# A sparse-attention and expert block: the first tile's heads select by counting, and three pieces of work change places

**Profiler page.** The page is one execution under the profiler, slowest core; times in us unless marked ns, Lnnn a source line. Parts: engine busy times, 40 slices in busy tenths (PEclk is TensorE's granted clock), DMA queues, the critical chain, the costliest instruction groups (busy, mean ns, idle before and its releaser), DMA issues. The chain is left out here.

```text
span 4366.4 us, 72054 instructions
## 1 busy us (share of the span) xinstructions
PE 3215.2 (74%) x23376; PEld 2511.4 (58%) x23376; DVE 3321.2 (76%) x9003; ACT 2512.1 (58%) x5468; POOL 1544.9 (35%) x3759
## 2 busy tenths in 40 slices
PE   2368887778667778877766777788776678877787
PEld 1256665656545666655554665666564466656566
DVE  5877788896487788889468778888829778888861
ACT  1256667665246666776426666667723566666652
POOL 2254344431135433443114444433312543444220
PEclk8577778777767777777777777777776777777777
DMA  3000000000000000000000000000000000000000
GB/s 107 1 1 4 4 4 1 4 2 5 3 4 1 4 4 4 4 1 2 5 3 4 4 2 3 4 3 3 1 8 3 1 4 4 4 1 4 2 3 3
DMA packets 23915, 24.89 MB, mean 6 GB/s; under 512 B 6278, under 2 KB 22679, under 8 KB 23450
## 3 DMA queue, kind: packets, MB, share of 16 engines
q1 hardware_dynamic: 13198, 12.11, 0.9%
q10 hardware_dynamic: 10252, 7.38, 0.6%
HBM read 15.30 MB, written 4.19 MB: 4 GB/s over the span
## 5 line engine op out<-in xcount | busy, mean ns | idle before, releaser
L931 ACT ACTIVATE signs<-scores,limit 128x256 bf16<-128x256 f32 (+6 forms) x896 | 742.1, 828 | 484.9 <-POOL limit L1079 403.7
L1260 DVE MAX8 tops<-rest 128x8 f32<-128x256 f32 (+6 forms) x896 | 741.9, 828 | 31.4 <-DVE rest L1253 0.3
L939 ACT ACTIVATE probs<-ring 128x512 f32<-128x512 f32 (+3 forms) x768 | 375.6, 489 | 392.9 <-PE ring L690 363.8
L689 PE MATMUL ring<-qT,kT 128*128 128x128 bf16 x2304 | 407.7, 255 | 246.8 <-ACT qT L888 122.9
L1085 POOL TENSOR_SCALAR rank_at<-sums 128x1 f32<-128x1 f32 x448 | 98.2, 219 | 1226.7 <-ACT signs L931 1221.1
L689 PEld LDWEIGHTS ring<-qT,kT 128*128 128x128 bf16 x2304 | 269.5, 118 | 326.4 <-issue 183.0
L1209 DVE TENSOR_SCALAR_CACHE_REDUCE scores<-sring 128x512 f32<-128x512 f32 (+3 forms) x768 | 400.9, 544 | 41.2 <-PE sring L663 37.9
L690 PE MATMUL ring<-identb,drop 128*128 128x128 bf16 x2304 | 408.5, 255 | 0.0
L931 ACT ACTIVATE signs<-scores,first_limit 128x256 bf16<-128x256 f32 (+6 forms) x448 | 371.1, 828 | 53.6 <-ACT signs L931 1.6
L1253 DVE SCALAR_TENSOR_TENSOR rest<-scores,limit 128x256 f32<-128x256 f32 (+6 forms) x448 | 393.9, 879 | 10.3
L1082 POOL TENSOR_SCALAR limit<-sums,step_size,limit 128x1 f32<-128x1 f32 x448 | 228.2, 509 | 472.0 <-ACT signs L931 472.0
(11 more groups left out here) (200 smaller groups left out, 7419.7 us busy)
## 6 DMA issues: line engine op xcount, KB each, us to landing
w<-in_W ACTq DMA_DIRECT2D x2, 2048.0 KB, 11.1
X<-in_x SPq DMA_DIRECT2D x32, 128.0 KB, 2.0
out<-X SPq DMA_DIRECT2D x32, 128.0 KB, 1.7
down_rows<-in_W_con ACTq DMA_DIRECT2D x1, 1024.0 KB, 5.5
up_rows<-in_W_expT SPq DMA_DIRECT2D x1, 1024.0 KB, 11.0
w_qkv<-in_WqkvT SPq DMA_DIRECT2D x1, 768.0 KB
down_tree<-in_down_tree ACTq DMA_DIRECT2D x1, 512.0 KB
up_tree<-in_up_tree SPq DMA_DIRECT2D x1, 512.0 KB
```

What stands on the lines that cost most here:

```text
L689: nc.tensor.matmul(ps[:, j * P:(j + 1) * P], kT[:, h, keys], qT[:, t % 2, h, :], start=(j == 0), stop=False)
L931: nc.scalar.activation(signs[:, 0:width], scores[:, n % NS, 0:width], ACT.Sign, bias=at, scale=-1.0, accum_out=sums[:, n % NR, j:j + 1]).t ...
L939: nc.scalar.activation(probs[:, ex[0] % NP, 0:cw], ps[:, 0:cw], ACT.Exp, scale=1.0 / SCALE)\
L1260: nc.vector.max(tops[:, i:i + 8], left).then_inc(s["dve_step"], 1)
```

**Old kernel.**

| | us |
|---|---|
| median of 3 runs | 4350.78 (4350.11 to 4366.71) |
| the profiled execution | 4368.12 |
| its span | 4366.4 |
| TensorE (matmul) busy | 3215.2 (74%) |
| VectorE busy | 3321.2 (76%) |
| ScalarE busy | 2512.1 (58%) |
| GpSimd busy | 1544.9 (35%) |

**Reference program.**

```python
D, H, N = 256, 16, 1024
dh = D // H
EPS2 = 0.0487
# q, k rotated by position, scores weighted by sqrt((1 + j) / (1 + i))
scores = jnp.where(tril[None, None, :, :], scores, -jnp.inf)
attn = jax.nn.softmax(scores, axis=-1)
kk = max(1, math.ceil(EPS2 * N))
vals, _ = jax.lax.top_k(attn, kk)
thresh = vals[..., -1:]
mask = (attn >= thresh).astype(attn.dtype)
masked = attn * mask
attn = masked / jnp.maximum(masked.sum(-1, keepdims=True), 1e-09)
out = jnp.einsum('bhij,bjhd->bihd', attn, v).reshape(B, N, D)
...
# the last layer, eight experts
idx = jnp.argmax(gates, axis=-1)
h = jax.nn.gelu(jnp.einsum('th,ehi->tei', xf, W1) + b1, approximate=False)
y = jnp.einsum('tei,eih->teh', h, W2) + b2
out = jnp.take_along_axis(y, idx[:, None, None], axis=1)[:, 0, :]
```

**Patch.** The heads of the first tile take the counted selection of the others. Their rows with fewer than 50 keys get a fixed first limit, no step and a rank of their own from the table, and `pick` has one more column with a floor. The preparation stage that makes the first limits (q = 4 and 5) now runs for tile 0 too, and the flag of every head is fetched. The addition of the experts' first half into `X` (stage 24) is placed on VectorE behind the slot's selection. The maxima of the group of four heads `g` are turned in slot `4g+2` and no longer in `4g+4`. Within a slot ScalarE and GpSimd take the first count of head `n+3` ahead of the third count of head `n+2`.

```diff
@@ -92,7 +92,7 @@
 def qstages_at(n, own):
 
     q, t = QSLOTS.get(n % H), n // H + 1
-    return [(q, t)] if own and q is not None and 0 <= t < T and (q, t) != (QSTAGES - 1, 0) else []
+    return [(q, t)] if own and q is not None and 0 <= t < T else []
 
 
 def rope_tables():
@@ -137,7 +137,11 @@
         more = above(mid) > AIM
         low, high = np.where(more, mid, low), np.where(more, high, mid)
     slope = (np.exp(-(mid[:, None] / w[None, :]) ** 2 / 2) / math.sqrt(2 * math.pi) / w[None, :] * keys).sum(1)
-    return np.stack([mid * SCALE, -SCALE / (2 * slope)], 1).astype(np.float32)
+    short = np.arange(N) < TOPK
+    above_row = np.where(short, np.arange(N) + 1, AIM)
+    middle = (np.arange(N) // P + 1) * P / 2 - above_row
+    return np.stack([np.where(short, 0, mid * SCALE), np.where(short, 0, -SCALE / (2 * slope)), np.where(short, MASK / 2, 0),
+                     -middle], 1).astype(np.float32)
 
 
 BIAS = {"down": slice(0, D), "qkv1": slice(D, 4 * D), "o1": slice(4 * D, 5 * D), "gate": slice(5 * D, 5 * D + E_X)}
@@ -431,6 +435,11 @@
     return H <= n < HEADS and n % 2 == 1
 
 
+def max_group(n):
+
+    return n // G if n % G == G // 2 and 0 <= n < HEADS else None
+
+
 def ring_marks(own, older):
 
 
@@ -438,9 +447,9 @@
     q_middle, q_last = {2: 1}, {0: 1, 3: 4}
     count, marks = 0, {}
     for n in slots(own, older):
-        if own and n % G == 0 and 0 <= n - G < HEADS:
+        if own and max_group(n) is not None:
             count += 1
-            marks["max", n // G - 1] = count
+            marks["max", max_group(n)] = count
         if own and second_of_pair(n - PV_LAG):
             count += 1
         if own and 0 <= n - LAG < HEADS:
...
@@ -529,8 +538,8 @@
 
         def counts_in(n, half):
 
-            return [(head, j) for head, j in ((n + 2, 2) if half == 0 else (None, 2), (n + 3, half))
-                    if head is not None and H <= head < HEADS]
+            return [(head, j) for head, j in ((n + 3, half), (n + 2, 2) if half == 0 else (None, 2))
+                    if head is not None and 0 <= head < HEADS]
 
         count_order = [c for n in range(-S_AHEAD, HEADS) for half in range(2) for c in counts_in(n, half)]
 
@@ -637,7 +646,7 @@
                                                         start=True, stop=True)
                             last.then_inc(s["dfilled"], 1)
                             qk_items[0] = items[0]
-                        elif q == 4 and t > 0:
+                        elif q == 4:
                             pe.wait_ge(s["emptied"], qk_items[0])
                             pe.wait_ge(s["drained"], ditems[0])
                             ps = dbank()
@@ -665,12 +674,12 @@
 
                     max_items = [0]
 
-                    def turn_max(n):
-
-                        pe.wait_ge(s["neg_ready"], n // G)
+                    def turn_max(g):
+
+                        pe.wait_ge(s["neg_ready"], g + 1)
                         ps = bank()
                         for a in range(G):
-                            last = nc.tensor.matmul(ps[MAX_ROW:MAX_ROW + 2, a * P:(a + 1) * P], k["neg_max"][:, (n // G - 1) % 2, a, :],
+                            last = nc.tensor.matmul(ps[MAX_ROW:MAX_ROW + 2, a * P:(a + 1) * P], k["neg_max"][:, g % 2, a, :],
                                                     identb[:, :], start=True, stop=True)
                         last.then_inc(s["filled"], 1)
                         max_items[0] = items[0]
@@ -850,8 +859,8 @@
                             gates[0] = items[0]
 
                     for n in slots(own, older):
-                        if own and n % G == 0 and 0 <= n - G < HEADS:
-                            turn_max(n)
+                        if own and max_group(n) is not None:
+                            turn_max(max_group(n))
                         if own and second_of_pair(n - PV_LAG - 1):
                             fold(n - PV_LAG - 1)
                         if own and 0 <= n - PV_LAG < H:
@@ -862,7 +871,7 @@
                             score(n + S_AHEAD)
                         if own and 0 <= n - LAG < HEADS:
                             score_turned(n - LAG)
-                        if own and H <= n + 1 < HEADS:
+                        if own and 0 <= n + 1 < HEADS:
                             count_far(n + 1)
                         for r, t in stages_at(n, own, older):
                             middle(r, t)
@@ -919,7 +928,7 @@
 
                         if j == 0:
                             act.wait_ge(s["copied"], copied_upto(n))
-                            act.wait_ge(s["guess_ready"], n // H)
+                            act.wait_ge(s["guess_ready"], n // H + 1)
                             at = first_limit[:, n // H % 2, n % H:n % H + 1]
                         else:
                             act.wait_ge(s["limit_set"], counted_upto(n, j - 1))
@@ -989,9 +998,9 @@
                             copy(unsentT[:, :], ps)
 
                     for n in slots(own, older):
-                        if own and n % G == 0 and 0 <= n - G < HEADS:
-                            h0 = n % H - G if n % H else H - G
-                            copy(qT[MAX_ROW:MAX_ROW + 2, (n - G) // H % 2, h0:h0 + G, :],
+                        if own and max_group(n) is not None:
+                            h0 = n % H // G * G
+                            copy(qT[MAX_ROW:MAX_ROW + 2, n // H % 2, h0:h0 + G, :],
                                  full()[MAX_ROW:MAX_ROW + 2, :].rearrange("p (a n) -> p a n", n=P))
                         if own and second_of_pair(n - PV_LAG):
                             copy(o_part[:, :], full()[:, 0:P])
@@ -1044,12 +1053,12 @@
                             link(nc.gpsimd.tensor_scalar(part[1], left, 1.0, 1.0, ALU.mult, ALU.mult))
                             nc.gpsimd.tensor_tensor(part[2], left, part[1], ALU.subtract).then_inc(s["parts_ready"], 1)
                         elif kk == 5:
-                            pool.wait_ge(s["form_ready"], t)
+                            pool.wait_ge(s["form_ready"], t + 1)
                             link(nc.gpsimd.tensor_tensor(spread[:, :], spread[:, :], k["root"][:, :], ALU.pow))
                             step, half = step_size[:, t % 2], t % 2
                             for i, part in enumerate(STEPS):
                                 nc.gpsimd.tensor_scalar(step[:, i, :], spread[:, :], k["guess"][:, t, 1:2], part, ALU.mult, ALU.mult)
-                            link(nc.gpsimd.tensor_scalar(first_limit[:, half, :], spread[:, :], k["guess"][:, t, 0:1], 1.0, ALU.mult, ALU.mult))
+                            link(nc.gpsimd.tensor_scalar(first_limit[:, half, :], spread[:, :], k["guess"][:, t, 0:1], k["guess"][:, t, 2:3], ALU.mult, ALU.add))
 
                             link(nc.gpsimd.tensor_scalar(spread[:, :], spread[:, :], 0.0, -MASK, ALU.is_equal, ALU.mult))
                             link(nc.gpsimd.tensor_tensor(first_limit[:, half, :], first_limit[:, half, :], spread[:, :], ALU.add))
@@ -1082,7 +1091,7 @@
                             nc.gpsimd.tensor_scalar(limit[:, r, 2:3], at, step, limit[:, r, 1:2], ALU.mult, ALU.add)\
                               .then_inc(s["limit_set"], 1)
                         else:
-                            link(nc.gpsimd.tensor_scalar(rank[:, r:r + 1], at, 0.5, -aim(t) / 2, ALU.mult, ALU.add))
+                            link(nc.gpsimd.tensor_scalar(rank[:, r:r + 1], at, k["root"][:, 0:1], k["guess"][:, t, 3:4], ALU.mult, ALU.add))
                             nc.gpsimd.tensor_scalar(far[:, r:r + 1], rank[:, r:r + 1], rank[:, r:r + 1], FAR, ALU.mult, ALU.is_gt)\
                               .then_inc(s["limit_set"], 1)
 
@@ -1135,6 +1144,9 @@
                 @block.vector
                 def _(dve):
                     ditems, lns, steps, copies = [0], [0], [0], [0]
+                    if not older:
+                        nc.vector.memset(pick[:, WINDOW:WINDOW + 1], MASK / 2).then_inc(s["floor_set"], 1)
+                        dve.wait_ge(s["floor_set"], 1)
 
                     def dfull():
                         ditems[0] += 1
@@ -1241,45 +1253,39 @@
                         t, r = n // H, n % NR
                         width = (t + 1) * P
                         sc, left = scores[:, n % NS, 0:width], rest[:, 0:width]
-                        if t == 0:
-                            dve.wait_ge(s["copied"], copied_upto(n))
-                            largest(n, link, ROUNDS)
-
-                            link(nc.vector.tensor_scalar(thr[:, 0:1], tops[:, TOPK - 1:TOPK], MASK / 2, None, ALU.max))
-                        else:
-                            dve.wait_ge(s["limit_set"], counted_upto(n, COUNTS - 1))
-
+                        dve.wait_ge(s["limit_set"], counted_upto(n, COUNTS - 1))
+
...
+                        nc.vector.scalar_tensor_tensor(left, sc, limit[:, r, 2:3], sc, ALU.is_gt, ALU.subtract, reverse1=True)\
...
```

(49 more changed lines are left out.)

**Outcome.** Change in run time: -4.8%.

The changed kernel takes 4145.99 us (4143.13 to 4149.56, 4 runs) beside 4350.44 us of the kernel before on the same chip: a ratio of 0.9521, 95% interval 0.95 to 0.9541, or 204 us less. The profiled execution took 4149.56 us, with a span of 4147.8.

The account below looks back on a forecast made before the run. The prediction took VectorE to set the pace in each batch's first tile, where counting would save 114 us, plus 30 us elsewhere and nothing for the counts' order: 4350.8 - 114 - 30 = 4207 us, range 4130 to 4290.

Parts of the forecast that it names:

- the order of the counts: ScalarE's counts within a slot: the new order was taken as worth nothing, ScalarE's idle time there being off the path.
- Counting in the first tile: First tile of each batch: 26 us less in each of three batches, about 36 in the first, together 114 us.
- TensorE's 64.5 us plus some for waiting: First tile, later batches: VectorE falls below TensorE's 64.5 us; with engines waiting for each other, the tile takes 73 us.
- The later sum and the earlier maxima: Elsewhere: less TensorE wait on qT copies (122.9 us) and VectorE wait on L821 (164.6 us); 30 us counted.
- The way to the other side: First tile: poor first limits make nearly every head repeat all rounds, about 4460 us; slower by over 0.5% had chance 0.05.

**Why the prediction came out right in the sum and wrong in its terms.**

**The sum.** Forecast were 4207 us with a range of 4130 to 4290; measured 4146, or 204 us less instead of 144. The direction and the range held, but by luck: one term was forecast at 114 us and is worth 44, another was forecast at nothing and carries most of the gain. The forecast placed most of the gain in the first tile of each batch; of the 218.6 us between the two profiled spans 179 lie in the other seven tiles.

**The main cause of the measured outcome is the order of the counts.** Taking the first count of one head ahead of the third count of another is one line. With this line alone the kernel before fell from 4357.6 to 4216.6 us; with it alone put back, the changed kernel rose from 4146 to 4369 us, 13 us slower than the kernel before. The step of the prediction that failed is the one that took nothing for it, because ScalarE's idle time there was off the path. The forecast gave no row for that. ScalarE's busy share of 58% does not show it either: in the fifth tile of the kernel before, ScalarE is busy for 9.2 of the 10.6 us of slot 7 and for 1.1 of the 6.0 us of slot 2 (means of batches 2 to 4), and with the order alone slot 7 fell to 8.0 us and slot 12 from 9.9 to 7.4. The page had the row that speaks against the forecast: 403.7 us of idle time ahead of the counts, released by a GpSimd instruction that itself had just waited for ScalarE. It is a round trip: the first count of a head goes to GpSimd, a limit comes back, and meanwhile ScalarE does nothing, mostly for 0.7 to 0.8 us (227 of 429 waits). It stood in nearly every slot of tiles 2 to 8, 429 times for 448 heads, ahead of the slot's copies and the next slot's exponentials. With the third count of another head placed between, the wait fell to 83.6 us. When 375 us of plain work were put ahead of each head's second count in the changed kernel, of which some 332 us did not fall into idle time, it took 108 us more; so ScalarE's time is on the path for part of the slots. Putting the order back brought about 397 us of idle time ahead of the counts; at the same share that accounts for roughly 130 of the 223 us, an estimate by proportion; what makes up the rest was not shown, and GpSimd's own order, which the same line changes, was not tested apart.

**Counting in the first tile: right on the work, wrong on the time.** The forecast was that VectorE's 89 us in this tile become 47 to 50 (measured between the outer masks: 86.29 to 47.19), that the tile then takes 73 us in the three later batches, and that all this gives 114 us. Between the mask of its first head and that of its last (the last steps of their selection) it took 95.3 us instead of 96.0 in the fourth batch, and 3.1 and 2.7 us less than before in the second and third. Only the first batch, where no older work runs beside, gained 32.4 us of the 36 forecast, and gave 8.2 back before its first mask, where the first limits and counts must now be made. With the first tile left to the maxima and the rest of the change kept, the kernel took 4190 us, so counting is worth 44 us. The two profiled executions differ by 51 us; of that, 25 us lie in the first batch's first tile and the stretch ahead of it, and 18 us in the first tiles of the later batches and the stretches ahead of them. The step that failed is the one that set TensorE's 64.5 us plus some for waiting as the tile's time. By the traces, two things took the room; no run takes them away one at a time. In the middle of the tile GpSimd holds up the loop of counts. The timeline of the changed kernel there:

```profile
3149.24 2.92 POOL L1057 TENSOR_TENSOR spread<-spread,root 128x16 f32<-128x16 f32 x1
...
3155.24 0.34 POOL L1087 TENSOR_SCALAR limit<-sums,step_size,next_limit 128x1 f32<-128x1 f32 x1
...
3155.94 0.40 ACT L940 ACTIVATE signs<-scores,limit 128x128 bf16<-128x128 f32 x1 [5.79 <-POOL limit L1088]
...
3156.69 0.16 PE L706 MATMUL dring<-one,far 128*1 128x1 bf16 x1 [4.71 <-POOL far L1095]
```

GpSimd makes the limits of the next tile in one piece, 6.0 us from 3149.24 to the first limit at 3155.24, and both ScalarE and TensorE stand behind it. In the last 40 us the experts of the older tile fill TensorE. Two stretches of the changed kernel, columns length, then busy us of TensorE, its weight loads, VectorE, ScalarE and GpSimd, and the granted TensorE clock:

```profile
3130.00:3150.00 20.00, 9.32 (x93) 8.13 (x93) 11.43 (x55) 12.27 (x36) 14.32 (x35) 0.50 0.01 2
3155.00:3195.00 40.00, 34.19 (x160) 26.07 (x160) 12.65 (x56) 22.31 (x67) 11.36 (x37) 0.69 0.01 4
```

GpSimd is the busiest engine of the first stretch, with 14.32 of 20 us. TensorE is busy for 34.19 of the 40 us of the second, VectorE for 12.65, and one wait of VectorE for the flag that sits behind the experts' products in TensorE's queue is 9.22 us long. From 3130 to 3176 us the granted clock is 0.50, the lower of TensorE's two levels (1.2 GHz); what that cost was not measured. Setting the tile by the busiest engine of the whole tile gives too little: TensorE's sum is 68.53 us, while the busiest engine of each of the 15 stretches between masks adds up to 81.3 of the 95.3 us. What fills the other 14 us is open.

**The later sum and the earlier maxima: 30 us forecast.** Put on top of the order they gave 26 us together (4216.6 to 4190.4 us, first tile by maxima in both). In the full change each is worth next to nothing: with the sum put back ahead of the selection the kernel took 4151.8 us, with the maxima turned later 4133.8 us. The size forecast was near; the reasons were poor. Of TensorE's wait of 122.9 us for copies into `qT`, half went with the order alone (63.0 us); in the full change ScalarE waits 204.0 us for the turned maxima and TensorE 88.9 us for copies into `oT` instead. VectorE's wait for the experts' products ahead of the sum that was moved fell from 164.6 to 49.1 us, but ahead of the experts' last sum it rose from 63.0 to 86.7. With the sum put back, slot 13 of the fifth tile took 7.5 us instead of 5.6 and the whole tile 119.2 instead of 119.1: the later slots took over what slot 13 gave.

**The way to the other side** (rows that miss their window and repeat seven rounds) did not occur: no maximum in the changed kernel reads the scores themselves, as the first of the repeated rounds would.

**The parts do not add up.** Order alone 141 us, the three others without the order none (4369.0 beside 4356.0 us), all four 204 us. The three others put 192 more counts on ScalarE (64 heads with three each). Without the order the first tiles and the stretches ahead of them got 29 us shorter, but tiles 2 to 8 got 32 us longer than before, ScalarE's wait for the limits was 502.4 us, and TensorE waited 158.4 us for copies into `oT`. Why these tiles got longer was not tested further.

**What to carry to other kernels.**

Where all engines walk through the same slots in order, an engine that is busy for 58% of the span can still be on the path in part of them: look at what it does between its first wait and the result that others need in the slot, not at its share. A round trip between two engines (count, limit, count) deserves a piece of independent work inside it, and its lack shows as idle time of the same length many times over (403.7 us in 429 waits, 227 of them of 0.7 to 0.8 us). When the busiest engine of a stretch is relieved, add up the busiest remaining engine slot by slot, including the long instruction chains of engines that had no part in it before. Even that was too little here, with 81.3 of 95.3 us, but nearer than the busiest engine's 68.53.

**What the runs showed of the hardware.**

TensorE's products were shorter in the kernel that waited less. The group of the experts' first products with the order put back, and then in the changed kernel:

```profile
L819 PE MATMUL ring<-xgT,w 128*128 128x128 f32 x2048 | 400.5, 323 | 6.9 <-ACT unsentT L897 6.8
```

```profile
L819 PE MATMUL ring<-xgT,w 128*128 128x128 f32 x2048 | 383.6, 312 | 2.8 <-ACT unsentT L897 2.6
```

The instructions are the same 2048; the mean granted clock of the two runs is 0.743 and 0.755, and all of TensorE's work, 23504 products in both, took 3233.0 and 3176.8 us. Up to 56 of the 223 us between these kernels come back in this way. A single group does not follow the run's mean: in the kernel before, at 0.747, this one took 313 ns a product, as in the changed kernel. The Trainium skill, in "TensorE: Matmul & The Clock Gate", section "What's actually happening", says that a gate passes part or all of the clock by how busy the engine has been lately; the two traces agree, with 0.743 where TensorE was busy for 74% of the span and 0.755 where it was busy for 77%.

GpSimd needs 2.93 us for a power of only 16 columns (32 times, 93.8 us in total), more than eight times one of its limit updates of 0.34 us in the timeline above. A load of a function table on ScalarE took 1.283 us; 85 of them stand ahead of the exponentials and 90 ahead of the gelus of the changed kernel, 225 us in all.
